# Count-table stage of a four-layer graph network: small compares on GpSimd, a one-column product to open a PSUM bank, loops written out

## The edit

The loops of the stage are written out on TensorE, VectorE, ScalarE and the SyncE queue in place of `Fori` loops of eight slots. The two compares for `src_hot` (128 columns each) go from VectorE to GpSimd, with a semaphore of their own, `src_ready`, for which TensorE waits beside `hots_ready`. The product of zeros that opens the next bank covers one column in place of 392. Register loads come four slots at a time on TensorE as before, and eight at a time on ScalarE and the SyncE queue in place of four.

```diff
             sp.wait_ge(ld_row, 16)
-            with sp.Fori(0, BSLOTS // BODY) as i:
-                for h in range(BODY // 4):
-                    rows = steps_at(mybir.EngineType.SP, i * BODY + (3 * BPAD + 4 * h), 4, A_ROWS - 1)
-                    for g in range(4):
-                        b = 4 * h + g
-                        sp.wait_ge(evacuated, i * BODY + (BANKS + b + 1))
-                        sp.dma_start(A_d[:, bass.ds(rows[g], 1), :], strips[:, b:b + 1, :]).then_inc(strip_out[b], 16)
+            for s in range(BSLOTS):
+                b = s % BODY
+                if b == 0:
+                    rows = steps_at(mybir.EngineType.SP, 3 * BPAD + s, BODY, A_ROWS - 1)
+                sp.wait_ge(evacuated, BANKS + s + 1)
+                sp.dma_start(A_d[:, bass.ds(rows[b], 1), :], strips[:, b:b + 1, :]).then_inc(strip_out[b], 16)
...
             sp.wait_ge(hots_ready, BSLOTS)
+            sp.wait_ge(src_ready, BSLOTS)
...
+            await_out(pool, "t_keys", 4)
+            for s in range(BSLOTS):
+
+                pool.wait_ge(counted, BANKS + s + 1 - HOTS)
+                for h in range(2):
+                    last = pool.tensor_scalar(src_hot[:, s % HOTS, h, :], key_row[:, 0:P], colT[:, 1, h, s:s + 1], None, ALU.is_equal)
+                last.then_inc(src_ready, 1)
             gather(L1, tab1, W_L1)
...
-            with dve.Fori(0, BSLOTS // BODY) as i:
-                for b in range(BODY):
-
-                    dve.wait_ge(counted, i * BODY + (BANKS + b + 1 - HOTS))
-                    for h in range(2):
-                        dve.tensor_scalar(src_hot[:, b % HOTS, h, :], key_row[:, 0:P], colT[:, 1, h, bass.ds(i * BODY + b, 1)], None, ALU.is_equal)
-                        last = dve.tensor_scalar(key_hot[:, b % HOTS, h, :], key_row, colT[:, 0, h, bass.ds(i * BODY + b, 1)], None, ALU.is_equal)
-                    last.then_inc(hots_ready, 1)
+            for s in range(BSLOTS):
+
+                dve.wait_ge(counted, BANKS + s + 1 - HOTS)
+                for h in range(2):
+                    last = dve.tensor_scalar(key_hot[:, s % HOTS, h, :], key_row, colT[:, 0, h, s:s + 1], None, ALU.is_equal)
+                last.then_inc(hots_ready, 1)
...
-            with act.Fori(0, BSLOTS // BODY) as i:
-                for h in range(BODY // 4):
-                    banks = steps_at(mybir.EngineType.Activation, i * BODY + (2 * BPAD + 4 * h), 4, (BANKS - 1) * 512)
-                    for g in range(4):
-                        b = 4 * h + g
-
-                        act.wait_ge(counted, i * BODY + (BANKS + b))
-                        act.wait_ge(strip_out[b], i * 16 + 16)
-                        act.activation(strips[:, b, :], flat[:, bass.ds(banks[g], KEYS)], ACT.Copy).then_inc(evacuated, 1)
+            for s in range(BSLOTS):
+                b = s % BODY
+                if b == 0:
+                    banks = steps_at(mybir.EngineType.Activation, 2 * BPAD + s, BODY, (BANKS - 1) * 512)
+
+                act.wait_ge(counted, BANKS + s)
+                act.wait_ge(strip_out[b], 16 * (s // BODY + 1))
+                act.activation(strips[:, b, :], flat[:, bass.ds(banks[b], KEYS)], ACT.Copy).then_inc(evacuated, 1)
...
-            with pe.Fori(0, BSLOTS // BODY) as i:
-                for h in range(BODY // 4):
-                    banks = steps_at(mybir.EngineType.PE, i * (2 * BODY) + 8 * h, 8, (BANKS - 1) * 512)
-                    for g in range(4):
-                        b = 4 * h + g
-
-                        pe.wait_ge(evacuated, i * BODY + (BANKS + b - 5))
-                        pe.matmul(flat[:, bass.ds(banks[2 * g], KEYS)], no_weights, key_row, start=True, stop=True)
-                        pe.wait_ge(hots_ready, i * BODY + (b + 1))
-                        for k in range(2):
-                            last = pe.matmul(flat[:, bass.ds(banks[2 * g + 1], KEYS)], src_hot[:, b % HOTS, k, :], key_hot[:, b % HOTS, k, :],
-                                             start=False, stop=True, skip_group_check=True)
-                        last.then_inc(counted, 1)
+            for s in range(BSLOTS):
+                b = s % (BODY // 2)
+                if b == 0:
+                    banks = steps_at(mybir.EngineType.PE, 2 * s, BODY, (BANKS - 1) * 512)
+
+                pe.wait_ge(evacuated, s + BANKS - 5)
+                pe.matmul(flat[:, bass.ds(banks[2 * b], 1)], no_weights, key_row[:, 0:1], start=True, stop=True, skip_group_check=True)
+                pe.wait_ge(src_ready, s + 1)
+                pe.wait_ge(hots_ready, s + 1)
+                for k in range(2):
+                    last = pe.matmul(flat[:, bass.ds(banks[2 * b + 1], KEYS)], src_hot[:, s % HOTS, k, :], key_hot[:, s % HOTS, k, :],
+                                     start=False, stop=True, skip_group_check=True)
+                last.then_inc(counted, 1)
```

More of the change, by code:

```diff
@@ L227, in gnn @@
         hots_ready, counted, evacuated = sem("hots_ready"), sem("counted"), sem("evacuated")
+        src_ready = sem("src_ready")
         strip_out = [sem(f"strip_out{b}") for b in range(BODY)]
```

## The computation

```python
edge_index = jnp.stack([src, dst])
h = jnp.maximum(_layernorm(x), 0.0)
x = x + _L0_gnn_ref(h, edge_index, ...)   # three rounds of: agg = segment_sum(h[src] * (src != dst), dst)
                                          # then two small products and a relu
h = jnp.maximum(_layernorm(x), 0.0)
x = x + _L1_gnn_ref(h, edge_index, ...)
h = jnp.maximum(_layernorm(x), 0.0)
x = x + _L2_gnn_ref(h, edge_weight, src, dst, ...)
h = jnp.maximum(_layernorm(x), 0.0)
x = x + _L3_gnn_ref(h, edge_index, ...)   # messages of src, gated by src and dst, summed over dst
return x
```

## The kernel as it stood

| | |
|---|---|
| time, median of 3 runs | 6052.37 us (6049.88 to 6052.72) |
| the profiled execution | 6048.34 us, span 6046.5 us |
| TensorE, share of the span busy | 90% |
| VectorE | 70% |
| ScalarE | 49% |
| GpSimd | 30% |

### One profiled run, no edit

One profiled execution on the slowest core, in us unless ns is written; L12 is line 12 of the kernel. 1 busy time (PEld: TensorE's weight loads), 2 busy tenths in 40 slices (PEclk: granted clock), 3 DMA queues, 4 the chain that ended last, 5 costly groups with the idle time before them and its releaser, 6 DMA issues.

```text
span 6046.5 us, 124489 instructions
## 1 busy us (share of the span) xinstructions
PE 5421.0 (90%) x30792; PEld 3581.4 (59%) x30793; DVE 4233.4 (70%) x11420; ACT 2946.6 (49%) x7039; POOL 1785.5 (30%) x1720
## 2 busy tenths in 40 slices
PE   3677777899999999799999998899999998988898
PEld 2333333588888888533333334677777777777775
DVE  4999999544344333577777778655555556999996
ACT  3566666211111110588888886433333335666664
POOL 1000000000000000166666665577777770000001
PEclk8999999999999999899999998899999999999999
DMA  4333333555455555222222221344444441222220
GB/s 93 102 127 128 128 128 128 185 188 186 175 189 186 198 190 188 66 61 60 61 60 61 61 60 49 89 94 97 94 96 96 96 96 71 89 108 88 103 88 22
DMA packets 424365, 662.48 MB, mean 110 GB/s; under 512 B 114951, under 2 KB 366818, under 8 KB 399071
## 3 DMA queue, kind: packets, MB, share of 16 engines
q1 hardware_dynamic: 345964, 527.79, 27.5%
q0 software_dynamic: 68144, 129.41, 8.7%
q10 hardware_dynamic: 10052, 2.53, 0.2%
HBM read 523.50 MB, written 135.13 MB: 109 GB/s over the span
## 4 chain that ended last, share of the span: by engine, by line
PE 69%; DVE 8%; issue 7%; ACT 5%; POOL 5%; DMA 3%; ACTq 2%; SPq 0%; DVEq 0%; POOLq 0%
PE ps L1556 20%; PE ps L1612 15%; PE ps L1754 6%; PE ps L1540 5%; POOL ring L576 5%; PE ps L1611 5%; DVE scaled L1141 4%; PE ps L1537 3%; ACT scaled L1241 3%; PE ps L1673 3%; PE ps L1454 2%; PE ps L1682 2%; DMA ring<-tab_L,idx_now 2%; PE ps L1689 1%; ACT scaled L1380 1%
## 5 line engine op out<-in xcount | busy, mean ns | idle before, releaser
L576 POOL DMA_INDIRECT ring<-tab_L,idx_now x1664 | 1697.1, 1020 | 3075.6 <-DMA idx_now<-idxT 2471.7
L1556 PE MATMUL ps<-planes 128*128 128x384 bf16 (+1 forms) x7350 | 1226.2, 328 | 15.6 <-DVE planes L867 12.2
L1556 PEld LDWEIGHTS ps<-planes 128*128 128x128 f16 (+1 forms) x7350 | 1036.9, 142 | 168.9 <-issue 19.3
L1298 ACT ACTIVATE scaled<-onehot,ring 128x128 f32<-128x128 f32 x2912 | 941.2, 390 | 223.4 <-PE ps L1612 115.9
L1612 PE MATMUL ps<-scaled,ring 128*128 128x512 f32 x1664 | 938.8, 646 | 0.0
L959 DVE TENSOR_TENSOR planes<-planes,ps 128x640 f32 x832 | 683.2, 821 | 249.9 <-PE ps L1612 249.8
L1754 PE MATMUL ps<-planes,scaled 128*128 128x128 f32 (+1 forms) x4900 | 756.7, 298 | 88.8 <-DVE scaled L1141 88.6
L1241 ACT ACTIVATE scaled<-ps 128x392 f16 x1184 | 588.5, 497 | 411.6 <-PE ps L1540 320.4
L1141 DVE TENSOR_TENSOR scaled<-scaled,planes 128x256 f32<-128x256 f32 x1225 | 776.4, 719 | 9.7 <-DMA planes<-A_d 6.7
L1754 PEld LDWEIGHTS ps<-planes,scaled 128*128 128x128 f32 (+1 forms) x4900 | 628.3, 190 | 208.7 <-DVE scaled L1141 103.8
L854 DVE TENSOR_SCALAR ring<-onehot,planes 128x392 f16<-128x392 f16 x2368 | 718.9, 304 | 0.0
(11 more groups left out here) (259 smaller groups left out, 6077.5 us busy)
## 6 DMA issues: line engine op xcount, KB each, us to landing
planes<-A_d SPq DMA_DIRECT2D x196, 1568.0 KB, 8.2
A_d<-scaled SPq DMA_DIRECT2D x1184, 98.0 KB, 1.7
planes<-rows_d SPq DMA_DIRECT2D x209, 256.0 KB
ring<-tab_L,idx_now POOLq DMA_INDIRECT x1664
real_row<-real_d SPq DMA_DIRECT2D x200, 32.0 KB, 4.1
tab_L<-planes SPq DMA_DIRECT2D x7, 574.0 KB, 3.8
planes<-w_d SPq DMA_DIRECT2D x209, 9.0 KB
x_keep<-planes SPq DMA_DIRECT2D x7, 448.0 KB, 3.0
```

Of the source, the lines that this page charges most:

```text
L576: pool.indirect_dma_start(ring[:, s, 0:width], None, table[:, :], bass.IndirectOffsetOnAxis(idx_now[:, h, s:s + 1], 0)).then_inc(gathered[ ...
L1298: last = act.activation(scaled[:, s % 4, m * P:(m + 1) * P], onehot[:, q % 2, g, :], ACT.Copy, scale=ring[:, s, D + m:D + m + 1])
L1556: last = pe.matmul(ps_agg(u), a_blk[n % ABUF][:, 0:w, k], q_rows[l % 2][:, k].rearrange("p t n -> p (t n)"), start=(k == 0), stop=(k == BL ...
```

## Forecast, written ahead of the run

VectorE was taken to bound the 1184-slot stage at 0.787 us a slot; turns of 0.14 and 0.2 us, two of each, gave 0.68, 0.11 less, so 127 us gained: about 5925 us, range 5755 to 6200.

## Measured

Slower: a run takes 8.0% more time than it did.

The changed kernel takes 6538.67 us (median of 8 runs, 6525.14 to 6541.66) against 6052.18 us (8 runs, 6045.11 to 6053.84): ratio 1.0803, 95% interval 1.0792 to 1.0815. It is 486 us slower.

What follows compares the result with a forecast made beforehand.

Steps and rivals of the forecast that it cites:

- the term that put 128 columns on GpSimd at 0.25 to 0.30 us: Count-table stage: GpSimd's one-input compare of 128 elements, estimated at 0.25 to 0.30 us from a two-input add's 2.33 ns an element.
- The turns between GpSimd and VectorE: Count-table stage: the two engines' compares exclude each other; VectorE holds the way about 0.2 us, GpSimd 0.14, two of each a slot.
- the change of hands: Where GpSimd and VectorE swap turns in the stage: about 0.13 us of each GpSimd compare overlaps and is hidden.
- VectorE bounded the stage: Count-table stage before the change: VectorE busy 400 of 400 us, its four compares making the 0.787 us slot.
- the written-out loops (GpSimd's apart) and the one-column product together are worth nothing: Count-table stage: both act on engines that have slack, so nothing was counted for them alone.
- a way to lose, 6270 to 6420 us: Count-table stage: no overlap at changes of hands, slot 1.10 us, kernel 6420 us; milder form 6270 us; slower overall had chance 0.34.

## Looking back

### Why the prediction was wrong

The forecast was a gain of 127 us (5925 us); the kernel lost 486 us (6052.18 to 6538.67 us). The loss is in the stage that builds the count table, 1184 slots of four compares each: from the first to the last of ScalarE's copies it took 932.0 us before and 1412.2 us after, 0.788 and 1.194 us a slot.

**The main cause: a compare of 128 fp16 columns costs GpSimd 0.577 us by itself, against 0.16 us on VectorE.** A slot has two, 1.15 us, more than all four compares took on VectorE together (0.79 us). With the small compares put back on VectorE and the rest of the change kept, the kernel took 6055.67 us, ratio 1.000 (0.9991 to 1.001) to the kernel before. With VectorE's own compares taken away, GpSimd's still came only every 0.577 us, and the stage took 1364.6 us. So of the 480 us that the stage grew, 433 are GpSimd's own price, and 48 came with VectorE's compares beside it.

**The step that failed** is the term that put 128 columns on GpSimd at 0.25 to 0.30 us. It was worked out from a two-input add of 896 columns at 2.33 ns a column, which gives 0.30 us for 128, and shaded down for having one input. The part by column came out near that: between 64 and 128 columns, one input and fp16, it measured 2.4 to 2.6 ns a column (0.31 to 0.33 us for 128). What was left out is a part that does not shrink with the columns, 0.25 to 0.29 us an instruction by a straight line through the two widths. A row of 896 columns alone can't show it: in 2.08 us it looks like rate. One input was no discount either. The Trainium skill ("GPSIMD Engine Reference", Performance versus the Vector engine) gives about 2.6 cycles an element for a two-input add, by estimate 2.2 ns at its 1.2 GHz; the add here took 2.33 ns. The same section of the Trainium skill gives 1.03 cycles an element for the shortest loop bodies; the one-input compare here did not come near that.

**The turns between GpSimd and VectorE**, which the prediction called the decider, are real and small here. It had each GpSimd compare wait 0.2 us for one of VectorE's and hid 0.13 us of it at the change of hands, so turns cost 0.14 us a slot. Measured: 0.597 us a small compare beside VectorE's, 0.577 without, 0.04 us a slot, 48 us in all. So the two terms missed in opposite directions: 0.68 us a slot forecast, plus 0.61 for the price of two compares (0.577 in place of 0.27 us each), less 0.10 for the turns, is the 1.19 measured. The right price alone, with the turns left as forecast, would have given 1.29 us a slot and about 6650 us, and with no turns 1.15 us and 6485 us. With three compares of VectorE and one of GpSimd in a slot, the slot was 0.733 us, 0.10 above VectorE's own 0.63; had each waited for the other's whole instruction it would have been about 1.2. The turns were read from fp32 adds with two inputs, 1.09 and 2.08 us long, and don't carry over at that size to short compares with one input. The Trainium skill ("SBUF — State Buffer", Who interferes with whom) has a GpSimd operation and a VectorE operation in its two-port modes block each other for the whole instruction. If the compares are of that kind, which no run shows, these runs don't agree: a slot lengthened by no more than 0.04 us with two compares on GpSimd and 0.10 us with one.

**What held:** VectorE bounded the stage; the written-out loops (GpSimd's apart) and the one-column product together are worth nothing while it does (ratio 1.000). The prediction had named a way to lose, 6270 to 6420 us, by engines that take turns without overlap. It had the right direction for the wrong reason and stopped short, and the stated range ended below it, at 6200 us.

**What was not foreseen:** TensorE's granted clock fell from 1.00 to 0.50 in the stage. It is not the main cause: with the 392-column product of zeros back and the compares still on GpSimd the clock was 1.00 and the kernel took 6513.42 us against 6538.67, so about 25 of the 486 us went with the clock and that product together.

### What to carry to other kernels

Before a small operation moves to GpSimd, price it with both terms, fixed and by column, from short instructions of its own kind; a long row hides the fixed part. Then compare the two lanes (what each engine needs for a slot): two compares on GpSimd made a lane of 1.15 us beside one of 0.47 and cost 8.0%, while one compare on GpSimd and three on VectorE gave 0.733 us a slot and a kernel of 5988.07 us, ratio 0.9891 (0.9875 to 0.9908). Work removed from an engine that is not the bound brings nothing at once: the shorter product of zeros was worth nothing that could be measured beside a busy VectorE (ratio 1.000, with the written-out loops), and beside GpSimd's compares the kernel that had it was the slower one, by 25 us.

### What the runs showed of the hardware

- GpSimd's one-input compare with a number for each partition, fp16 in and out, 128 partitions: 0.577 us for 128 columns and 0.412 us for 64, from start to start with VectorE idle (one run each).
- Beside VectorE's compares of 392 columns the same took 0.597 and 0.442 us, and two of VectorE's took 0.67 us together beside those of 128 columns, where 0.23 + 0.30 = 0.53 us is their time alone.
- The granted TensorE clock at the same pace of slots (1.18 to 1.19 us) was 1.00 with three products of 392 columns a slot and 0.50 with two and one of a single column; with two and one of a single column it was 1.00 every 0.788 us, 0.99 every 0.825 us and 0.83, a mix of both levels, every 0.884 us. 0.50 and 1.00 are its levels of 1.2 and 2.4 GHz. At the lower one, two products took 0.83 us together, at the higher one 0.50.
